# A skewed residual stream, a rewritten first attention and a per-expert gate in a four-layer decoder on eight cores

## The chip, the cores and the metric

One Trainium2 chip, all 8 cores. Four batches of 512 tokens with 128 channels; two cores share a batch and do the same work up to the last layer, where each takes half of the tokens. The metric is the time of one execution in microseconds (us), that of the slowest core.

## The reference, cut to what matters

```
x = x + L0_xattn(LN(x), ctx)      # 16 heads of 8, 77 keys, boolean masks, softmax, output projection
x = x + L0_ffn(LN(x))             # 8 experts; each takes its 128 best tokens of 512 (expert choice):
                                  #   y_e = (silu(x Wg_e) * (x Wu_e)) Wd_e,  out = sum_e gate_e(token) * y_e
x = x + L1_xattn(LN(x), ctx)      # pointer attention over a window of 3 keys, five rules
x = x + L1_ffn(LN(x))             # 6 layers of: x = attn(shift(x)) + x ; x = ff(shift(x)) + x
x = x + L2_xattn ... L2_ffn ... L3_xattn ... L3_ffn      # not touched
```

`shift(x)` gives the upper 64 channels of a token from the token before it (zero for the first); the lower 64 channels stay. `attn` has 16 heads of 64, l2-normed and rotated queries and keys, and a causal window of 32; `ff` is a layernorm, two 341-wide products, gelu and a product back. The stage called L1F here is LN plus these six layers.

## The kernel before

Activations lie transposed in SBUF: 128 partitions are channels, 512 columns are tokens. Each engine runs its own program, and semaphores order them. `X` is the residual between stages. Each of the eight sub-layers begins with a layernorm in two halves: TensorE centres (L117), ScalarE squares (L135), TensorE sums (L122), VectorE adds eps (L140), GpSimd takes the power -0.5 (L145), TensorE spreads it (L129), VectorE multiplies (L150). `keep_warm` (L161) issues products that nobody reads.

**L0X**, the first attention. Scores are made twice. First with queries on partitions in bf16 (`XM_QB`, `XM_KBB`, L267), only for the row maximum, which VectorE reduces (L338); the maxima are turned, split in two bf16 parts, and join the second, f32 product with keys on partitions (L282, L283), whose exponentials go straight into the value product and into one with ones for the sums (L298). VectorE then takes the reciprocal of 128x512 (L351) and multiplies. In the wait VectorE does the preparations of later stages, `l1x_early_vector` and `l1f_early_vector` (L951, L952, after the constants `ROPE` and `BANDS` are loaded).

**L0F**, the experts. `l0f_tensor` runs 16 pairs of gate and up products (L410, L413) while VectorE finds the 128 best tokens of each expert on 8 partitions (L471, L472, 16 rounds). Then the gate is split in three bf16 parts (L473 to L482), spread to all partitions per expert (L430), multiplied onto the 16 hidden tiles `F_H` (L486), and the 16 down products (L424) accumulate in one PSUM bank that is added to X (L488).

**L1F**. The 512 tokens are two halves b = 0 and 1 (`TS` = 256). 12 streams i = 2*layer + b; each has two units u = 2i and 2i+1 of eight heads. Steps of a unit: `P0` to `P5` project (L812, P0 to P3 are q and k tiles, P4 and P5 values), VectorE rotates (L995) and sums squares (L998), `R` is ScalarE's square root, GpSimd adds (L1057) and scales (`K0` to `K3`, L1064), `P6` to `P9` turn (L821). `S0` to `S3` score (L766, VectorE L933, L937), `X` exponentiates (L863), `E` sums (L940), GpSimd normalises (L1045), `T` turns (L776), `C` multiplies values (L793), `D` copies (L873). Steps of a stream: `F0` the output projection (L832) and the first residual add into `Y` (L1010), `F1` to `F3` the layernorm, `F4` to `F6` the two wide products with gelu (L848, L849, L889, L1022), `F7` the product back (L853) and the second residual add (L1026). `N` makes the layer's rotation tables (L958, four multiplies, only on b = 0) and the shifted copy `L_SH` for the projections.

Stream i+2 starts from what F7 of stream i wrote; the stream i+1 of the other half fills the time. The order of steps is a list per engine, `ORDER`, run for i = -2 to 13; the first digit of a step is added to 2i for its unit. Each engine takes its list strictly in order.

`l1f_shift` copies `Y` (columns 1 to 512) into `L_SH` (for N) or `L_SF` (for F0): lower channels as they are (L965), upper channels from one column to the left (L968, or L970 and L971), with the half's edge column kept in `BND` (L967).

Of the kernel before, what the change touches and what calls it, by code (L numbers as in the profile page):

```python
# [60 lines left out]
def build(nc, a, out):  # L61

    with ExitStack() as ctx:
# [130 lines left out]
        def ln2_pool(pool, k, n=T):  # L194
# [39 lines left out]

        MASK_ROW, LO_ROW = 48, 32
        XM_ROWS = c(T, BF16)
        XM_SEL = c(H0, BF16)
        XM_PICK = c(H0 * S2, BF16).rearrange("p (h k) -> p h k", h=H0)
        XM_P = [c(T) for _ in range(8)]
        XM_RC = c(T)  # L240
        XM_CX = c(T)
        HG = [(0, 6), (6, 12), (12, 16)]
        ST_BANKS = [3, 4, 6, 7]
        (l0_set, l0_proj, l0_k, l0_kb, l0_b, l0_v, l0_q, l0_mask, l0_score, l0_max, l0_turn, l0_nmt, l0_st, l0_exp, l0_pv,
         l0_rc, l0_cx, l0_wo) = [sem("l0_" + n) for n in "set proj k kb b v q mask score max turn nmt st exp pv rc cx wo".split()]

        def l0x_tensor(pe):
# [23 lines left out]
            for t in range(NT):
                mm = pe.transpose(PS[0:H0, 5, t * P:(t + 1) * P], XM_NM[:, t, :], IDF[:, :])
            mm.then_inc(l0_turn, 1)

            pe.wait_ge(l0_nmt, 2)
            pe.wait_ge(l0_set, 5)
            for j in range(H0):
                m, s = j // 4, j % 4
                o = PS[0:S2, ST_BANKS[j % 4], :]
                if j >= 4:  # L280
                    pe.wait_ge(l0_exp, j - 3)
                pe.matmul(o, XM_KB[:, 4 * s + m, :], XM_Q, start=True, stop=False)  # L282
                pe.matmul(o, XM_PICK[:, 4 * s + m, :], XM_ROWS, start=False, stop=True).then_inc(l0_st, 1)  # L283
                if m >= 1 and s == 1:
                    l0x_pv(pe, m - 1)
            l0x_pv(pe, 3)
            keep_warm(pe, 11, bank=6)
            for i in range(2):
                pe.wait_ge(l0_cx, i + 1)
                pe.matmul(PS[:, 5 * i, 0:T // 2], L0W[:, 3, :], XM_CX[:, i * T // 2:(i + 1) * T // 2],  # L290
                          start=True, stop=True).then_inc(l0_wo, 1)

        def l0x_pv(pe, m):
            pe.wait_ge(l0_exp, 4 * m + 4)
            for part in range(2):
                for s in range(4):
                    w = XM_ONE[0:S2, m, :] if part else XM_VB[0:S2, 4 * s + m, :]
                    mm = pe.matmul(PS[QW * s:QW * s + QW, 1 + part, :], w, XM_P[(4 * m + s) % 8][0:S2, :], start=m == 0, stop=m == 3)  # L298
            mm.then_inc(l0_pv, 1)

        def l0x_scalar(act):
# [4 lines left out]
            act.wait_ge(l0_set, 2)  # L306
# [431 lines left out]
        def proj_bank(j):  # L738
            return PROJ + j % 2
# [1180 lines left out]
```

## Time and profile before

| what | us |
|---|---|
| median of 3 runs (lowest, highest) | 911.2 (907.64, 914.27) |
| the profiled execution | 909.69 |
| its span on the slowest core, 6 | 907.8 |
| spans of the eight cores | 899.4 to 907.8 |
| mean granted TensorE clock of the cores, share of full | 0.974 to 0.981 |
| TensorE busy | 800.2 (88%) |
| VectorE, ScalarE, GpSimd busy | 593.6, 497.4, 377.0 |
| DMA | 43.85 MB |

The profiled execution is 1.9 us longer than its span; times inside it count from the span's start.

### The profile page before, as it was taken

What the parts mean: (1) busy time and instruction counts of PE and PEld (TensorE: products, weight loads), DVE (VectorE), ACT (ScalarE), POOL (GpSimd) and SP (SyncE); (2) the same over time, 40 slices, a digit from 0 to 9 for tenths busy, and PEclk for the clock granted to TensorE, in tenths of its full rate; (3) what the DMA queues carried; (4) which work ended last, traced back from release to release, by engine and by line L of the source; (5) the groups of instructions that cost most, each with busy time, mean ns of one, the idle gap of its engine ahead of it and who ended that gap; (6) DMA issues with size and microseconds to landing.
All of it is one profiled execution on the core that took longest, in us unless ns stands there. A gap on an engine that the chain in (4) does not pass through costs nothing.

```text
span 907.8 us, 18191 instructions; the slowest of 8 cores (899.4 to 907.8 us)
## 1 busy us (share of the span) xinstructions
PE 800.2 (88%) x7099; PEld 504.0 (56%) x7108; DVE 593.6 (65%) x1196; ACT 497.4 (55%) x894; POOL 377.0 (42%) x468
## 2 busy tenths in 40 slices
PE   6889897689798989888998989798977899988998
PEld 5254365256465656555655656465665644653487
DVE  3428755587878888888878787878732444347544
ACT  2225212477677777767776777677733352125542
POOL 3005302675656565747565666656512400000000
PEclk9989899899999999999999999999969999999999
DMA  7400000022104111311211122102203200400000
GB/s 205 149 1 0 1 1 0 24 69 67 25 25 106 53 25 48 83 53 25 77 54 54 48 64 81 39 26 65 59 2 118 88 1 0 185 1 1 1 1 7
DMA packets 21265, 43.85 MB, mean 48 GB/s; under 512 B 7773, under 2 KB 11068, under 8 KB 20284
## 3 DMA queue, kind: packets, MB, share of 16 engines
q1 hardware_dynamic: 21180, 42.69, 15.9%
q8 instruction: 57, 0.93, 0.4%
q14 instruction: 28, 0.23, 0.1%
HBM read 31.54 MB, written 0.13 MB: 35 GB/s over the span
## 4 chain that ended last, share of the span: by engine, by line
PE 56%; DVE 23%; ACT 11%; issue 8%; POOL 1%; DMA 0%; ACTq 0%; another core or an unknown queue 0%; DVEq 0%; SPq 0%; POOLq 0%
PE PS L812 8%; DVE ARENA L995 5%; PE PS L832 5%; PE PS L1271 5%; PE PS L1266 5%; PE PS L161 5%; ACT ARENA L919 4%; DVE ARENA L998 4%; PE PS L793 3%; PE PS L848 2%; PE PS L117 2%; PE PS L424 2%; PE PS L849 2%; PE PS L282 2%; PE PS L776 2%
## 5 line engine op out<-in xcount | busy, mean ns | idle before, releaser
L812 PE MATMUL PS<-WQKV,ARENA 128*128 128x512 f32 x288 | 153.4, 635 | 28.6 <-issue 14.8
L1057 POOL TENSOR_TENSOR ARENA<-ARENA 128x256 f32<-128x256 f32 x192 | 135.4, 726 | 63.0 <-DVE ARENA L995 63.0
L145 POOL TENSOR_TENSOR LN_R<-LN_S,NHALF 128x2 f32<-128x2 f32 (+1 forms) x32 | 21.3, 676 | 318.2 <-DVE LN_S L140 318.1
L995 DVE TENSOR_TENSOR ARENA<-PS,ARENA 128x1024 f32<-128x1024 f32 x96 | 116.9, 1217 | 21.2 <-ACT ARENA L905 20.3
L1045 POOL TENSOR_TENSOR ARENA<-ARENA 128x384 f32<-128x384 f32 x96 | 80.1, 839 | 99.2 <-DVE ARENA L942 99.1
L1064 POOL TENSOR_TENSOR ARENA<-ARENA 128x512 f32<-128x512 f32 x96 | 98.0, 1043 | 3.6 <-ACT ARENA L898 1.7
L905 ACT ACTIVATE ARENA<-PS 128x512 f32<-128x512 f32 x96 | 57.2, 596 | 60.7 <-PE PS L812 60.7
L812 PEld LDWEIGHTS PS<-WQKV,ARENA 128*128 128x128 f32 x288 | 48.7, 193 | 69.9 <-issue 34.4
L821 PE MATMUL PS<-IDF,ARENA 128*128 128x128 f32 x384 | 62.6, 286 | 19.0 <-POOL ARENA L1064 18.6
L933 DVE TENSOR_REDUCE ARENA<-PS 128x4 f32<-128x384 f32 x96 | 51.5, 537 | 25.3 <-PE PS L766 24.7
L868 ACT ACTIVATE ARENA<-PS 128x512 f32<-128x512 f32 x96 | 56.9, 592 | 18.1 <-PE PS L776 17.2
L135 ACT ACTIVATE LN_Q<-PS 128x256 f32<-128x256 f32 (+1 forms) x32 | 11.9, 372 | 98.8 <-PE PS L117 98.7
L998 DVE TENSOR_REDUCE ARENA<-ARENA 128x8 f32<-128x512 f32 x96 | 64.8, 675 | 0.0
L821 PEld LDWEIGHTS PS<-IDF,ARENA 128*128 128x128 f32 x384 | 41.4, 141 | 39.1 <-POOL ARENA L1064 29.3
L937 DVE TENSOR_TENSOR ARENA<-PS,ARENA 128x384 f32<-128x384 f32 x96 | 53.6, 558 | 10.1 <-DVE ARENA L933 0.5
L940 DVE TENSOR_REDUCE ARENA<-ARENA 128x4 f32<-128x384 f32 x96 | 52.5, 547 | 9.0 <-ACT ARENA L863 8.7
L793 PE MATMUL PS<-ARENA,MOEW 128*64 128x64 f32 x1536 | 57.0, 229 | 0.8 <-ACT ARENA L868 0.8
L793 PEld LDWEIGHTS PS<-ARENA,MOEW 128*64 128x64 f32 x1536 | 50.2, 142 | 12.5 <-ACT ARENA L868 9.6
L161 PE MATMUL PS<-LN_W 128*128 128x128 f32 x418 | 56.6, 287 | 0.0
L919 ACT ACTIVATE ARENA<-PS 128x512 f32<-128x512 f32 x96 | 53.7, 588 | 2.6 <-PE PS L821 2.6
L863 ACT ACTIVATE ARENA<-ARENA 128x384 f32<-128x384 f32 x96 | 50.1, 522 | 9.1 <-DVE ARENA L937 8.2
L161 PEld LDWEIGHTS PS<-LN_W 128*128 128x128 f32 x418 | 53.1, 201 | 2.1 <-issue 1.2
(337 smaller groups left out, 1526.6 us busy)
## 6 DMA issues: line engine op xcount, KB each, us to landing
WQKV<-L1F_qkv SPq DMA_DIRECT2D x12, 768.0 KB, 4.6
MOEW<-MOEW SPq DMA_DIRECT2D x36, 256.0 KB, 3.4
MOEW<-L2F_w SPq DMA_DIRECT2D x2, 2048.0 KB, 11.5
MOEW<-L3F_w SPq DMA_DIRECT2D x2, 2048.0 KB, 12.0
WO<-L1F_wo SPq DMA_DIRECT2D x6, 512.0 KB
W<-L1F_w SPq DMA_DIRECT2D x6, 341.0 KB
MOEW<-MOEW SPq DMA_DIRECT2D x12, 128.0 KB, 3.2
MOEW<-L0F_g SPq DMA_DIRECT2D x1, 1024.0 KB, 8.1
```

Of the source, the lines that this page charges most:

```text
L161: pe.matmul(PS[:, bank, 0:P], CENTER, CENTER, start=True, stop=True)
L793: mm = pe.matmul(PS[half(v), PV_BANK + n, j * TS + t * P + r * QS:j * TS + t * P + (r + 1) * QS], values, L_PK[2 * n + j][:, r, v, t, :], ...
L812: pe.matmul(PS[:, proj_bank(p), :], L_SH[:, t * P:(t + 1) * P], W_QKV[:, g, q, :], start=True, stop=True).then_inc(p_proj, 1)
L821: mm = pe.transpose(PS[:, proj_bank(j), h * P:(h + 1) * P], L_QK[j][:, h * P:(h + 1) * P], IDF[:, :])
L868: act.activation(L_PK[n].rearrange("p r v t n -> p r (v t n)"), PS[:, PT_BANK:PT_BANK + 2, 0:2 * NTS * QS], ACT.Copy).then_inc(p_pte, 1)
L905: act.activation(L_SQ[p % 2], PS[:, proj_bank(p), :], ACT.Square).then_inc(p_sq, 1)
L919: act.activation(dst[:, 4 * g:4 * g + 4, t0:t0 + P], src, ACT.Copy).then_inc(p_tev, 1)
L995: dve.tensor_tensor(L_T12[p % 2].rearrange("p k (h d) -> p k h d", h=8), raw, both, ALU.mult).then_inc(p_t12, 1)
L998: dve.tensor_reduce(L_SS[:, 8 * p:8 * p + 8], L_SQ[p % 2].rearrange("p (h d) -> p h d", h=8), AX, ALU.add).then_inc(p_ss, 1)
L1045: pool.tensor_tensor(seen(n), seen(n), by_query(L_RS[n]), ALU.mult).then_inc(p_nrm, 1)
L1057: ins = pool.tensor_tensor(qk[:, :, v, :], t1[:, :, v, :], t2[:, :, 1 - v, :], ALU.add)
L1064: pool.tensor_tensor(qk, qk, along(L_RN[:, 8 * p:8 * p + 8], DH), ALU.mult).then_inc(p_qk, 1)
```

## The change

Three parts, in one edit.

**Skewed stream.** `Y` becomes [128, 2*(256+1)]. The lower channels of token t of half b stand in column t of the half, the upper channels in column t+1, so that the first 256 columns of a half read as the shifted tokens. `L_SH`, `L_SF` and `l1f_shift` are gone; TensorE reads `Y` itself. Each write into `Y` is now two instructions, one per 64 channels, and two one-column copies keep the edge through `BND`. `N` holds only the tables. `ORDER` is replaced on all four engines.

```diff
-            y = Y[:, 1 + b * TS:1 + (b + 1) * TS]
             if s == 0:
                 dve.wait_ge(p_out, 2 * i + 1)
-                dve.tensor_tensor(y, y, PS[:, 7, 0:TS], ALU.add).then_inc(p_y, 1)
-                dve.wait_ge(p_y, 2 * i + 2)
-                if i:
-                    dve.wait_ge(p_sf, i)
-                l1f_shift(dve, b, 1, L_SF, p_sf)
+                if b:
+                    dve.tensor_copy(before(b), BND[64:P, 1:2])
+                for rows, y in channels(b):
+                    ins = dve.tensor_tensor(y, y, PS[rows, 7, 0:TS], ALU.add)
+                ins.then_inc(p_y, 1)
+                if b == 0:
+                    dve.wait_ge(p_y, 2 * i + 2)
+                    dve.tensor_copy(BND[64:P, 1:2], last(b))
...
-            "pe": "1S0 2P0 2P1 0T2 0C0 0T3 2P2 2P3 1S1 0C1 2P4 2P5 2P6 1S2 2P7 1T0 2P8 1S3 2P9 1T1 3P0 3P1 1T2 1C0 1T3 "
-                  "3P2 1C1 3P3 2F0 3P4 2S0 2F1 3P5 2F2 2S1 3P6 2F3 2S2 3P7 2F4 2F5 2T0 2F6 2S3 3P8 2F7 3P9 2T1",
-            "dve": "1E0 2P1 2P2 2P3 1S1 1S2 1E1 1E2 1S3 1E3 3P0 3P1 3P2 3P3 2F0 2S0 2F2 2S1 2F3 2E0 2S2 2F4 2F5 2E1 2F6 "
-                  "2S3 2F7 2E2 4N 2E3 3S0 4P0",
-            "pool": "2K2 2K3 1X1 1X2 1X3 3P0 3P1 3P2 3P3 3K0 2F2 3K1 3K2 2X0 3K3 2X1 2X2 2X3 4P0 3X0 4P1 4P2 4P3 4K0 4K1",
+            "pe": "2P9 1T1 2S0 3P0 3P1 1T2 1C0 1T3 3P2 1C1 3P3 2F0 2S1 2F1 3P4 2F2 3P5 2F3 2S2 3P6 2F4 3P7 2F5 2F6 2S3 "
+                  "3P8 3P9 2F7 2T0 3S0 4P0 4P1 2T1 2T2 4P2 4P3 3S1 2T3 2C0 2C1 4P4 4P5 3S2 4P6 4P7 3S3 3T0 4P8",
+            "act": "1X3 1T1 3P0 0D1 1T2 3P1 1T3 3P2 1D0 1D1 3P3 3R 2X0 2F1 3P4 3P5 2X1 2F3 2F4 3P6 3P7 2F5 2F6 2X2 3P8 "
+                  "3P9 2X3 2T0 4P0 4P1 2T1 2T2 4P2 4P3 2T3 3X0 4R 4P4 2D0 4P5 3X1 3X2 4P6 4P7 3T0 4P8 4P9",
+            "dve": "1P0 1P1 1P2 1P3 0F0 0S1 0F2 2N 0F3 0S2 0F4 0E0 0E1 0F5 0F6 0S3 0E2 0F7 0E3 1S0 2P0 2P1 2P2 2P3 1S1 "
+                  "1E0 1S2 1E1 1E2 1S3 1E3 2S0",
+            "pool": "3P0 3P1 3P2 3P3 2F2 3K0 3K1 3K2 3K3 2X0 2X1 2X2 4P0 2X3 4P1 4P2 4P3 4K0 4K1 3X0 4K2 4K3 3X1 3X2 3X3",
```

**First attention.** Scores once, in f32, with queries on partitions (TensorE, 4 tiles of 128 queries, 12 heads and then 4); VectorE reduces the maximum and subtracts it in place of the bf16 pass; ScalarE exponentiates; VectorE sums and takes reciprocals; GpSimd normalises 8 heads at a time (the last 8 heads of the last tile VectorE); TensorE turns each head (16 groups of four), ScalarE copies, TensorE multiplies values. `MSK_T` and `PAD_T` and their DMAs are gone. The keys and values of the next attention (`l1x_keys_tensor`) move from L0F to the end of L0X. The preparations stand ahead of the first maximum:

```diff
             dve.tensor_scalar(XM_Q, PS[:, 5, :], L0B[:, 0:1], DK0 ** -0.5, ALU.add, ALU.mult).then_inc(l0_q, 1)
...
             l1x_early_vector(dve)
             l1f_early_vector(dve)
...
+            l0x_shift(dve, 0)
+            l0x_shift(dve, 1)
+            l0x_sums(dve, 0)
+            l0x_shift(dve, 2)
+            l0x_sums(dve, 1)
+            l0x_shift(dve, 3)
+            l1x_weights_vector(dve)
+            l0x_sums(dve, 2)
+            l0x_sums(dve, 3)
```

Part of `l1x_early_vector` goes to GpSimd (`l1x_early_pool`) and to the start of L0F (`l1x_rules_vector`).

**Experts.** The three bf16 parts of the affinity are made before the search ends, on 96 partitions (three groups of 32), and one instruction after the search masks them. The down products follow the gate and up products with a lag of two, each expert into its own bank; ScalarE keeps the first five results, and the gate is multiplied onto the result of each expert, which is added to X at once:

```diff
-            for i in range(N0):
-                dve.wait_ge(f_mid, i + 1)
-                dve.wait_ge(f_bc, i // 2 + 1)
-                dve.tensor_tensor(F_H[i], F_H[i], PS[:, 5 * (i // 2 % 2), :], ALU.mult).then_inc(f_h, 1)
-            dve.wait_ge(f_down, N0)
-            dve.tensor_tensor(X[:, :], X[:, :], PS[:, 1, :], ALU.add).then_inc(x_done, 1)
+            for e in range(NE):
+                if e < NKEPT:
+                    dve.wait_ge(f_kept, e + 1)
+                    dve.wait_ge(f_bc, e + 1)
+                    part = F_O[e]
+                    dve.tensor_tensor(part, part, PS[:, e % 2, :], ALU.mult).then_inc(f_scaled, 1)
+                else:
+                    dve.wait_ge(f_kept, e + 1)
+                    dve.wait_ge(f_down, 2 * e + 2)
+                    part = F_T[e % 2]
+                    dve.tensor_tensor(part, F_GS[e - NKEPT], PS[:, D_BANKS[e % 2], :], ALU.mult).then_inc(f_scaled, 1)
+                dve.wait_ge(f_scaled, e + 1)
+                ins = dve.tensor_tensor(X[:, :], X[:, :], part, ALU.add)
+            ins.then_inc(x_done, 1)
```

The gates are spread from step 10 of the 16 pairs on.

## Rows read from the trace of the kernel before

**Rows 1.** Busy time of each engine by stretch: L0X, L0F, L1F, two streams of it.

```profile
0.00:60.72 60.72, 47.51 (x214) 23.47 (x214) 22.66 (x56) 14.95 (x29) 7.85 (x18) 0.97 0.46 132
60.72:122.35 61.63, 56.64 (x163) 29.76 (x164) 42.02 (x84) 20.88 (x41) 22.04 (x18) 0.89 0.00 0
...
256.86:298.60 41.74, 38.20 (x453) 24.95 (x453) 33.85 (x66) 31.40 (x54) 26.59 (x33) 1.00 0.25 71
298.60:342.06 43.46, 38.19 (x453) 24.93 (x453) 35.50 (x70) 31.40 (x54) 26.83 (x34) 1.00 0.15 41
...
147.31:694.40 547.09, 476.69 (x5464) 310.24 (x5464) 417.23 (x809) 375.00 (x649) 324.53 (x404) 0.98 0.18 49
```

**Rows 2.** Chain that ended last, L1F: start us, us, what.

```profile
256.86 3.47 PE PS L832 x16
260.35 0.43 DVE Y L1010
260.81 0.76 DVE ARENA L965
...
261.99 0.70 PE PS L117 x2
...
275.30 1.11 PE PS L812 x2
...
298.60 3.47 PE PS L832 x16
...
318.76 1.11 PE PS L812 x2
```

**Rows 3.** Instructions of VectorE in order of time, L1F.

```profile
257.52 1.22 DVE L995 TENSOR_TENSOR ARENA<-PS,ARENA 128x1024 f32<-128x1024 f32 x1 [0.15 <-ACT ARENA L905]
...
272.99 0.48 DVE L1026 SCALAR_TENSOR_TENSOR Y<-PS,B,Y 128x256 f32<-128x256 f32 x1 [0.53 <-PE PS L853]
...
274.07 0.29 DVE L965 TENSOR_SCALAR ARENA<-Y 64x256 f32<-64x256 f32 x1
274.37 0.15 DVE L970 COPY ARENA<-BND 64x1 f32<-64x1 f32 x1
274.44 0.75 DVE L971 COPY ARENA<-Y 64x255 f32<-64x255 f32 x1
```

**Rows 4.** GpSimd in order of time, L1F.

```profile
264.16 0.70 POOL L145 TENSOR_TENSOR LN_R<-LN_S,NHALF 128x2 f32<-128x2 f32 x1 [2.74 <-DVE LN_S L140]
...
285.75 4.05 POOL L1064 TENSOR_TENSOR ARENA<-ARENA 128x512 f32<-128x512 f32 x4
```

**Rows 5.** VectorE and GpSimd at once: timeline, then lines (ns min/median/max, first and last start).

```profile
229.07 2.06 DVE L958 TENSOR_TENSOR ARENA<-ROPE,QKS 128x256 f32<-128x256 f32 x4
229.12 1.06 POOL L1045 TENSOR_TENSOR ARENA<-ARENA 128x384 f32<-128x384 f32 x1 [2.71 <-DVE ARENA L942]
...
L958 DVE TENSOR_TENSOR ARENA<-ROPE,QKS x24: 410/418/1050, 147.3 to 573.2; 128x256 f32<-128x256 f32 x24
...
L1161 DVE TENSOR_TENSOR ARENA<-ARENA x2: 481/954/1427, 705.9 to 790.2; 128x308 f32<-128x308 f32 x2
...
L1192 POOL TENSOR_TENSOR SEL<-STACKS x8: 1460/1466/1702, 701.2 to 711.4; 128x768 bf16<-128x768 f32 x8
```

**Rows 6.** L0X: the load of `BANDS` (duration ns, start, landing) and the maxima.

```profile
L1642 SPq DMA_DIRECT2D BANDS<-c_bands x1: 691/691/691, 12.4 to 12.4; - x1
...
DMA to landing us min/median/max: 14.7/14.7/14.7
...
19.30 6.00 DVE L338 TENSOR_REDUCE ARENA<-PS 128x6 f32<-128x462 f32 x12 [1.79 <-PE PS L268]
```

**Rows 7.** Chain that ended last, L0F.

```profile
69.96 0.96 PE PS L410 x2
...
103.66 3.78 PE PS L424 x4
...
118.18 3.45 PE PS L424 x8
```

More of the change, by code:

```diff
@@ L235, in build @@
[L235 to L240, printed above, removed]
-        XM_CX = c(T)
[L242 to L245, printed above, removed]
+        XM_L = [c(H0 * S2).rearrange("p (h k) -> p h k", h=H0) for _ in range(NT)]
@@ L286, in l0x_tensor @@
[L286 to L299, printed above, removed]
+            pe.wait_ge(l0_mask, 2)
@@ new lines, in build, with l0f_gate @@
+        f_logit, f_sub, f_exp, f_aff, f_turn, f_bc, f_gu, f_silu, f_up, f_mid, f_down, f_vec, f_topk, f_rest, f_parts, f_kept, f_scaled = [
+            sem("f_" + n) for n in "logit sub exp aff turn bc gu silu up mid down vec topk rest parts kept scaled".split()]
+        TOPK_DONE = 4 + 2 * (CAP // 8) + 1
+        def l0f_gate(pe, e):
+            if e == 0:
+                pe.wait_ge(f_topk, TOPK_DONE)
+            elif 2 <= e < NKEPT + 2:
+                pe.wait_ge(f_scaled, e - 1)
+            elif e >= NKEPT + 2:
+                pe.wait_ge(f_kept, e - 1)
+            pe.matmul(PS[:, e % 2, :], F_SEL[:, e:e + 1].to_broadcast([P, P]), F_GB, start=True, stop=True).then_inc(f_bc, 1)
@@ L593, in l1x_early_vector, with l1x_weights_vector @@
-            pre.step(dve.tensor_reduce(A_REL, A_T[0][:, 0:NT, :], AX, ALU.add))
+                dve.tensor_tensor(A_OH[:, w * NT:(w + 1) * NT, :], over(IOTA[:, :], NT), along(A_IX[:, w, :], S2), ALU.is_equal).then_inc(a_vec, 1)
+        def l1x_weights_vector(dve):
+            dve.wait_ge(a_we, 1)
+            dve.tensor_reduce(A_WM[:, 1:2], A_W, AX, ALU.add).then_inc(a_vec, 1)
+            dve.wait_ge(a_vec, 5)
+            dve.reciprocal(A_WM[:, 2:3], A_WM[:, 1:2]).then_inc(a_vec, 1)
+            dve.wait_ge(a_vec, 6)
+            dve.tensor_scalar(A_W, A_W, A_WM[:, 2:3], None, ALU.mult).then_inc(a_we, 1)
@@ new lines, in l1x_early_pool @@
+        def l1x_early_pool(pool):
+            pre = Steps(pool, a_pre)
+            pool.wait_ge(l1x_loaded, 16 * 6)
+            pre.step(pool.tensor_copy(A_PTR, PTR_I[:, :]))
+            pre.step(pool.tensor_copy(A_IDS, IDS_I[:, :]))
+            for w in range(3):
+                pre.step(pool.tensor_scalar(A_IX[:, w, :], A_PTR, float(w), float(S2 - 1), ALU.add, ALU.min))
+                pre.step(pool.tensor_scalar(A_IX[:, w, :], A_IX[:, w, :], 0.0, None, ALU.max))
+            pool.wait_ge(a_vec, 4)
+            pre.step(pool.tensor_tensor(A_T[0][:, 0:NT, :], A_OH[:, 0:NT, :], over(A_IDS, NT), ALU.mult))
@@ L923, in l1f_vector @@
             l1f_tables(dve, 0)
-            ln2_vector(dve, LN_L1F, X, Y[:, 1:T + 1])
+            for i, at in halves(T):
+                ln_vector_rs(dve, LN_L1F + i, bank=1 + i, **at)
+            for i in range(NS):
+                dve.wait_ge(ln_bc, LN_L1F + i + 1)
+                dve.wait_ge(ln_kept, LN_L1F + i + 1)
+                for rows, y in channels(i):
+                    ins = dve.tensor_tensor(y, LN_C[rows, i * TS:(i + 1) * TS], PS[rows, 1 + i, 0:TS], ALU.mult)
+                ins.then_inc(ln_out, 1)
             dve.wait_ge(ln_out, LN_L1F + 2)
+            dve.tensor_copy(before(1), last(0)).then_inc(p_pre, 1)
             dve.wait_ge(p_y, 1)
@@ L1025, in l1f_ff_vector @@
                 dve.wait_ge(p_out, 2 * i + 2)
-                dve.scalar_tensor_tensor(out=y, in0=PS[:, 6, 0:TS], scalar=B2[:, 0:1], in1=y,
-                                         op0=ALU.add, op1=ALU.add).then_inc(p_y, 1)
+                if b:
+                    dve.tensor_copy(before(b), BND[64:P, 0:1])
+                for rows, y in channels(b):
+                    ins = dve.scalar_tensor_tensor(out=y, in0=PS[rows, 6, 0:TS], scalar=B2[rows, 0:1], in1=y, op0=ALU.add, op1=ALU.add)
+                ins.then_inc(p_y, 1)
+                if b == 0:
+                    dve.wait_ge(p_y, 2 * i + 3)
+                    dve.tensor_copy(BND[64:P, 0:1], last(b))
         def l1f_pool(pool):
```

412 lines of the change are left out of this document (256 added, 156 removed), and 2 rows, old and new, of the table ORDER.

## The prediction

> **What bounds the kernel now.** I read the busy time by stretch first [rows 1]. L1F takes 547.09 of the span's 907.8 us, so a saving per stream there counts some ten times; L0X (60.72) and L0F (61.63) count once. In L1F no engine is full: in a stream of 41.74 us TensorE is busy 38.20, VectorE 33.85, ScalarE 31.40, GpSimd 26.59. The rest is waiting inside a cycle, so the second view is the chain of waits [rows 2]. A stream has two legs. From the start of F0 (256.86) to the next unit's P0 (275.30) it is 18.44 us; from that P0 to the next F0 (298.60) 23.30. In the following stream the first leg is 20.16 (298.60 to 318.76) and the second again 23.30 (to 342.06, where that stretch ends [rows 1]). The odd leg holds the four table multiplies of N: 20.16 - 18.44 = 1.72 us. The streams alternate between 41.74 and 43.46, ten intervals between the 12 streams' F0 at this pace, five of each, and a last one without the next unit's projections. The third view is VectorE in order of time, to see what the shifts cost where they stand.
>
> **Skewed stream, F0.** From the first add (260.35) to the centring product (261.99) it is 1.64 us [rows 2]: add 0.43, L965 0.76, edge and upper copies. After: two adds over 64 channels. Work runs along columns, so each costs what the whole did, 0.43; two are 0.86, with the handover 0.05 and, on b = 1, the edge copy 0.15 ahead [rows 3]: about 0.95. Saves 0.7.
>
> **Skewed stream, F7 and N.** From the second add (272.99 [rows 3]) to P0 (275.30 [rows 2]) it is 2.31 us: add 0.48, sums of another unit, L965 0.29, L970 0.15, L971 0.75. After: 2 x 0.48 and 0.05 to 0.15, about 1.05, and P0 is free. TensorE has T0 and S0 ahead of P0 in its list, about one us, which lies beside those adds. Saves 1.2. That the halves don't overlap I take from the same rows: L970, which starts at partition 64, begins only at 274.37, as L965, from partition 0, ends (274.36); L971, from 64 again, begins at 274.44 before L970 ends at 274.52. The Trainium skill ("VectorE: DVE Perf Modes", section "Two Vector instructions with no wait between them") says that an instruction whose operands start in another group of 32 partitions than the one before starts only when all earlier ones have finished. By that rule, the trace agrees; it speaks against the change, as adds that overlapped like L970 and L971 (0.08) would make each pair that much cheaper.
>
> **The lists.** Of the 1.9 us saved I take 0.6 back. GpSimd's list now has 2F2 ahead of 3K0, and all four K behind it; 3K0 therefore waits for the layernorm even when its own root is ready, and who waits for that is TensorE's 3P6. ScalarE's has 3R 2X0 2F1: the exponential and its change of table stand ahead of the layernorm's square. Bounds: 0 (all hidden beside TensorE's 38.20 of 41.74 [rows 1]) to 1.4 us. I followed each engine's list by hand with durations of such rows and found the leg from F1 to F7 about 0.7 longer and the leg from P0 to F0 unchanged. So 1.3 saved per stream, 10 x 1.3 = 13 us.
>
> **The tables.** N moves between F2 and F3, where VectorE waits for GpSimd's power and TensorE's spread; the 1.72 us would vanish there. But what does GpSimd do then? The power, 0.70 us, and straight after it the four K, 4.05 us without a gap [rows 4]. And L958 reads two tensors from SBUF. Where a GpSimd instruction ran beside it, one L958 took 1050 ns against a median of 418, and GpSimd's L1045 took 1.06 [rows 5]. With a whole queue on GpSimd the one case is L1161: 1427 ns against 481 inside L1192's eight back-to-back instructions, one of which took 1702 against 1466 [rows 5]: the two take turns, an instruction each. The Trainium skill ("SBUF", section "Who interferes with whom") calls this an exclusive lock of a port pair that VectorE and GpSimd share; by it whoever is second waits for the whole instruction. So: table 1 runs (0.42), the power waits for it (0.3) and runs 0.7, table 2 (0.4), K0 1.0, table 3 0.4, K1 1.0, table 4 0.4. That is 0.42 + 0.7 + 0.4 + 1.0 + 0.4 + 1.0 + 0.4 = 4.3 us, and F3's multiply is queued behind it on VectorE; it would have been ready 1.6 us after F2. The cost is 2.7 us in place of 1.72, so +1.0 in five streams: +5 us. Bounds: +0.2 in place of 1.72 if there were no exclusion (-7.6 us), and if GpSimd kept the port through all four K, 4.8 in place of 1.72 (+15 us). I take the turns, since L1161 is the nearest row.
>
> **The rest of L1F.** In the fill unit 0's scores no longer wait behind unit 1's projections: about -1.5. The last residual add becomes four of 64 channels, the first layernorm's output four halves: +0.7 and +0.3, against the first N's shift. Last stream: -0.5. L1F in all: -13 + 5 - 1.5 + 0.5 = -9 us.
>
> **L0X.** The new order has `l1f_early_vector` ahead of the first maximum on VectorE, and it waits for `BANDS`. This is issued at 12.4 and lands 14.7 later, at 27.1 [rows 6]; two loads less ahead of it may make it 26.2. Before, that wait stood behind the whole maximum and cost nothing; now every shift of the attention is queued behind it, where scores could be had by 18. From 27 on VectorE sets the pace. Twelve maxima over 4 x 1232 elements took 6.00 us, 1.5 a tile; the subtraction by L995 (1024 in 1.22 [rows 3]) 1.4 a tile; sums by the same pace 1.6 and reciprocal and waits 0.15. So 4 x 2.9 + 4 x 1.75 + 0.6 (weights) + 0.7 (the last eight heads) = 19.9: 46.9. Behind it come, estimated where no row is named, GpSimd's last normalisation (616 elements at 4.05 / 4 per 512 [rows 4]: 1.25), four turns with copies 3.5, VectorE's copy 0.7, values 0.5, the moved keys 0.9 on TensorE and 0.8 on ScalarE ahead of the last context copy, that copy 0.4, projection 0.7, add 0.5: 9.3, so 56.2. TensorE idles while VectorE waits, so its clock will be at 1.2 GHz in part: +1. L0X ends at 57.2 in place of 60.72: -3.5. Bounds: all at the low level, when the f32 scores (four passes of 462 columns) come too late, 63; no clock loss and the load at 26.2, 54.
>
> **L0F.** The gate work behind the search (L473 to L482) and the serial down products go. TensorE becomes the bound: 32 gate and up products and 16 down products at 3.45 / 4 = 0.86 [rows 7], 41.4, and, estimated, eight gates in bf16 at a quarter of that, 1.8, the turned affinities 0.5, and 0.8 of waiting for the search, which still takes the 16 rounds of the same width, at step 10. From 69.8 [rows 7] that is 114.3, then multiply 0.7 and add 0.7: 115.8 in place of 122.35. TensorE no longer pauses, so the stretch at the low clock (four in 3.78 us for two products [rows 7]) goes too; it is in this sum. VectorE's eight multiplies and eight adds (0.7 each, 11 us from 98) lie beside TensorE's last 16; the adds read two tensors of SBUF and meet GpSimd as above, up to 1 us each, and one stall of a gate may show: +0.5. So -6.
>
> **Sum.** -9 - 3.5 - 6 = -18.5 on the profiled 909.7, 891.2. The median of the runs is 1.5 above the profiled one: 892.7, so 893.
>
> **The rivals.** (a) The tables hide: no exclusion worth its name, 893 - 12.6 = 880. For it: the power is a small instruction, and K0 may come late. Against: rows 5. Chance 0.2. (b) GpSimd keeps the port through the K, or L0X stays at the low clock all through: +10 or +6, 899 to 903. Chance 0.17. (c) The lists are better than I found, nothing of the 0.6 is lost and the leg from P0 to F0 shortens by 0.7: 893 - 13 = 880, with (a) as well 867. Chance 0.08. (d) Slower than before: the square of 2F1 sits behind 3R on ScalarE, and 3R behind VectorE's 3P3. In my walk R frees F1 within 0.1 us of F1's own data, so every further us that VectorE's four P take past F0's end is a us of period. If the P come 3 us late (their squares are in turn queued behind 1T2, 1T3 and 0D1 on ScalarE), that is 10 x 3 = 30: 923. It decides at about 1.9 us per stream. For it: no slack; against: VectorE's P now stand together, without other steps between. Chance 0.06. (e) The shifts weren't in the way and TensorE's queue is the bound, so that L1F stays as it was: 902. Against: 3.5 us of each stream TensorE isn't busy. Chance 0.07.
>
> **How the numbers follow.** Forecast 0.42, (a) 0.2, (b) 0.17, (c) 0.08, (d) 0.06, (e) 0.07. The range reaches from (a) and the upper half of (c), 873, to (b), 904; what is left out is (d) and the far end of (c). The forecast's own range is 886 to 899. 1% (9 us, about what a measurement of this kernel can tell from no change) is at 902.1: faster 0.81 (the forecast, (a), (c), most of (b)), the same 0.13 ((e), the rest of (b)), slower 0.06.
>
> **What would show it.** In the profile after, the distance from one output projection F0 to the next: 40.4 us in streams without tables, 43.1 with. The table multiplies spread over some 4 us with GpSimd's scalings between them and two of them near 1400 ns; if all four take 420, (a) is right. VectorE idle from about 18 to 27 in L0X, ended by nothing that computes. The end of L0X at 57, that of L0F 55.6 us later. It would be wrong if the period is above 42, if the first maximum starts before 25, or if TensorE waits in L0F after the search.

## The result, and the profile after

Eight cores, three rounds beside the kernel before: the changed kernel took 910.65 us in the median of four runs (900.18 to 948.34), the kernel before 912.07 (907.64 to 914.27). Executions in which one die ran at a lower clock, as happened with both kernels, are left out from here on (919.99 and 948.34 of the changed kernel, and most of the first four experiments, which are therefore compared by the stages of their other cores); the changed kernel's other two took 900.18 and 901.31. The ratio to the kernel before is 0.990, 95% interval 0.986 to 0.994. The forecast was 893 us, its range 873 to 904, and faster by 2%; measured was 1% faster. The profiled execution took 901.31, its span 899.5 on core 6 (888.4 to 899.5 over the cores), and the mean granted clock fell from 0.974 to 0.981 down to 0.958 to 0.971. All spans got shorter and all clocks lower: that is the first thing to see.

Busy time by stretch, core 6 after: L0X, L0F, L1F, then L2X and L2F, and two streams of L1F. They answer to [rows 1]; below them the two stretches of the kernel before for L2X and L2F. The columns behind the length are busy time and instructions of TensorE, its weight loads, VectorE, ScalarE and GpSimd, then granted clock, DMA share and GB/s.

```profile
0.00:58.04 58.04, 43.05 (x288) 27.94 (x288) 26.39 (x50) 17.93 (x38) 16.67 (x27) 0.93 0.47 137
58.04:116.24 58.20, 54.24 (x155) 28.68 (x156) 41.01 (x88) 25.92 (x49) 24.74 (x21) 0.92 0.00 1
141.20:676.55 535.35, 474.18 (x5464) 309.33 (x5464) 413.48 (x792) 377.13 (x649) 323.15 (x404) 0.97 0.18 50
676.55:700.00 23.45, 20.39 (x96) 16.18 (x96) 5.54 (x11) 4.65 (x10) 15.11 (x16) 0.72 0.58 199
700.00:772.80 72.80, 71.77 (x197) 37.13 (x199) 29.69 (x69) 24.82 (x38) 1.38 (x2) 0.91 0.00 1
288.32:329.75 41.43, 37.92 (x453) 24.66 (x453) 35.13 (x68) 31.53 (x54) 26.73 (x34) 1.00 0.16 43
329.75:370.85 41.10, 37.85 (x453) 24.66 (x453) 33.24 (x64) 31.61 (x54) 26.43 (x34) 1.00 0.27 72
```

```profile
694.40:712.42 18.02, 14.80 (x96) 11.37 (x96) 5.71 (x11) 4.54 (x10) 14.61 (x16) 1.00 0.66 259
712.42:781.00 68.58, 67.61 (x196) 33.31 (x198) 29.94 (x68) 24.71 (x38) 1.79 (x3) 0.98 0.00 0
```

On core 6 L1F ends at 676.55 in place of 694.40, 17.9 us earlier; 18.5 had been forecast. Then L2X, whose code is the same instruction for instruction, takes 23.45 us in place of 18.02, and L2F 72.80 in place of 68.58: 9.65 us are given back in two stages that the edit doesn't touch. Over all cores (medians, before and after): L0X 61.7 and 58.1, L0F 58.7 and 57.4, L1F 545.6 and 535.0, L2X 18.0 and 23.4, L2F 68.6 and 72.7; L1X (25.0), L3X (13.0) and L3F (111.6) are the same.

The chain of waits through the layernorm of L2X shows where the time goes. After:

```profile
676.59 2.07 PE PS L117 x4
...
682.72 1.92 PE PS L161 x8
684.63 1.71 PE PS L129 x8
```

And the same products of the kernel before:

```profile
694.45 1.13 PE PS L117 x4
...
697.78 1.00 PE PS L161 x8
698.78 1.07 PE PS L129 x8
```

The same eight products took 1.92 us against 1.00: TensorE ran them at 1.2 GHz, and before at 2.4. Slices of 5 us, after:

```profile
680.00:685.00 5.00, 5.00 (x23) 4.48 (x22) 0.32 (x2) 1.68 (x3) 2.70 (x3) 0.50 1.05 347
...
700.00:705.00 5.00, 4.96 (x19) 4.60 (x20) 0.92 (x5) 1.32 (x4) 0.95 (x2) 0.50 0.00 0
705.00:710.00 5.00, 5.00 (x29) 4.96 (x28) 0.85 (x2) 0.00 (x0) 0.43 (x1) 0.60 0.02 5
```

before, in the same two stages:

```profile
695.00:700.00 5.00, 5.00 (x40) 4.52 (x39) 0.85 (x4) 2.89 (x7) 2.25 (x3) 1.00 0.71 246
...
715.00:720.00 5.00, 5.00 (x40) 4.80 (x39) 0.92 (x3) 0.00 (x0) 1.13 (x2) 1.00 0.00 0
```

In 5 us TensorE got through 19 to 29 products in place of 40, busy all the time in both. A column of busy time can't show this; the granted clock (the third from the end) does.

Inside L1F the streams run at 41.43 (with tables) and 41.10 us (without) from F0 to F0, on every core and in every stream, in place of 43.46 and 41.74. The forecast was 43.1 and 40.4.

### The profile page after: what moved, and what is told of

Same layout as the page of the kernel before. It is cut to its first block, busy times and chain, and to the rows that moved or that the text cites. A ratio compares the mean times of both kernels' runs of the same rounds, so it can differ in the third digit from the quotient of the medians.

```text
span 899.5 us, 18319 instructions; the slowest of 8 cores (888.4 to 899.5 us)
## 1 busy us (share of the span) xinstructions
PE 800.6 (89%) x7165; PEld 515.1 (57%) x7174; DVE 592.1 (66%) x1176; ACT 507.8 (56%) x911; POOL 387.2 (43%) x480
## 4 chain that ended last, share of the span: by engine, by line
PE 51%; DVE 23%; issue 9%; ACT 7%; POOL 6%; DMA 2%; SPq 1%; DVEq 0%; POOLq 0%; ACTq 0%
PE PS L972 7%; DVE ARENA L1147 6%; PE PS L161 5%; PE PS L1431 5%; PE PS L1426 5%; PE PS L952 5%; POOL ARENA L1224 2%; PE PS L1008 2%; DVE ARENA L1150 2%; PE PS L935 2%; PE PS L1009 2%; POOL ARENA L1217 2%; DMA BANDS<-c_bands 2%; PE PS L981 2%; PE PS L129 2%
## 5 line engine op out<-in xcount | busy, mean ns | idle before, releaser
L972 PE MATMUL PS<-WQKV,Y 128*128 128x512 f32 x288 | 152.2, 630 | 11.1 <-DVE ARENA L1147 6.4
L972 PEld LDWEIGHTS PS<-WQKV,Y 128*128 128x128 f32 x288 | 47.2, 191 | 50.6 <-issue 22.5
L981 PE MATMUL PS<-IDF,ARENA 128*128 128x128 f32 x384 | 59.3, 288 | 12.2 <-ACT ARENA L1079 8.1
L1105 DVE TENSOR_TENSOR ARENA<-PS,ARENA 128x384 f32<-128x384 f32 x96 | 53.6, 558 | 10.4 <-DVE ARENA L1101 0.9
L161 PE MATMUL PS<-LN_W 128*128 128x128 f32 x396 | 59.5, 306 | 0.0
L161 PEld LDWEIGHTS PS<-LN_W 128*128 128x128 f32 x396 | 56.1, 220 | 1.5 <-issue 0.4
L935 PE MATMUL PS<-IDF,ARENA 64*128 64x64 f32 x768 | 45.0, 237 | 13.5 <-ACT ARENA L1028 12.9
L981 PEld LDWEIGHTS PS<-IDF,ARENA 128*128 128x128 f32 x384 | 42.8, 144 | 23.9 <-POOL ARENA L1224 17.9
L935 PEld LDWEIGHTS PS<-IDF,ARENA 64*128 64x128 f32 x768 | 32.1, 139 | 41.9 <-issue 25.5
L952 PE MATMUL PS<-ARENA,MOEW 128*64 128x64 f32 x1536 | 55.1, 230 | 0.7 <-ACT ARENA L1028 0.7
```

Source lines behind the costliest of these rows:

```text
L161: pe.matmul(PS[:, bank, 0:P], CENTER, CENTER, start=True, stop=True)
L935: mm = pe.transpose(PS[:, PT_BANK + r, sub(c, QS)], L_P[n][half(r), c // NTS, c % NTS, :], IDF[half(r), half(r)])
L952: mm = pe.matmul(PS[half(v), PV_BANK + n, j * TS + t * P + r * QS:j * TS + t * P + (r + 1) * QS], values, L_PK[2 * n + j][:, r, v, t, :], ...
L972: pe.matmul(PS[:, proj_bank(p), :], tokens(i % NS)[:, t * P:(t + 1) * P], W_QKV[:, g, q, :], start=True, stop=True).then_inc(p_proj, 1)
L981: mm = pe.transpose(PS[:, proj_bank(j), h * P:(h + 1) * P], L_QK[j][:, h * P:(h + 1) * P], IDF[:, :])
```

## The experiments

The theories that were told apart: the low clock behind L1F comes from the end of the new L1F (1) or from elsewhere (2, 3); how L0X is bound (4, 5); where a stream's saving comes from (6, 7, 8). A table of L2X and L2F stands behind the last experiment.

**l1f_only.** The kernel before with the new L1F and its lists alone; L0X and L0F are old.

> Only the skewed stream and its lists are put into the kernel before; L0X and L0F stay as they were. Theory 1 (the new L1F hands TensorE over at the low clock level): L1F about 535 us, and L2X again 23 to 24 us in place of 18.0, L2F 4 us longer, granted clock near 0.5 over most of the 30 us around the start of L2X; time about 12 - 9.5 = 2.5 us under the kernel before. Rival 2 (what was given back comes from the changes in L0X and L0F, or from nothing in L1F): L2X 18.0 and L2F 68.6 as before; time 12 us under it, ratio 0.987.

On cores 0, 1, 4, 5, 6 and 7 L1F took 529.4 to 535.7, L2X 19.6 to 23.4 in place of 18.0, L2F 66.9 to 72.8. What was given back comes with the new L1F: rival 2 falls. Three cores had only 1.6 us more in L2X, and 68.6 in L2F, though TensorE's last wait ahead of L2X was the same 2.99 us on all of them.

**drain_warm.** The changed kernel with products that nobody reads in the waits of the last stream and behind F7.

```diff
             elif s == 1:
+                if i == UNITS // 2 - 1:
+                    keep_warm(pe, 5)
                 pe.wait_ge(p_y, 2 * i + 2)
...
             through_units("pe", attend, ...)
+            keep_warm(pe, 14)
```

(2, 5, 6 and 5 more ahead of F2, ahead of and behind F3 and ahead of F7.)

> The changed kernel, with 37 products that nobody reads in TensorE's waits of the last stream, after its F0 up to the layernorm of L2X, where no other unit's work fills them (gaps of 0.5 to 3.0 us). Theory 1: the low clock at the start of L2X comes from these gaps; with them filled the clock is 1.00 from 685 on, L2X is 18 to 18.5 us again and L2F 68.6, time 8 to 9.5 us under the changed kernel, ratio to the kernel before near 0.980. Rival 3 (the low level has another cause, further back or in L2X itself): L2X stays at 23 to 24, time equal to the changed kernel or up to 1 us above it for the added products.

L2X took 18.0 us on seven cores and 18.5 on the eighth: theory 1, as far as L2X goes. In L2F cores 1 and 4 came to 66.9 and core 3 to 72.4, so it isn't settled by this alone.

**before_add4.** The opposite: the good kernel made bad. Only the last residual add of L1F is cut in four, as the skewed layout needs.

```diff
-            dve.tensor_tensor(X[:, :], X[:, :], Y[:, 1:T + 1], ALU.add).then_inc(x_done, 1)
+            for b in range(NS):
+                for rows in (slice(0, 64), slice(64, P)):
+                    at = slice(b * TS, (b + 1) * TS)
+                    ins = dve.tensor_tensor(X[rows, at], X[rows, at], Y[rows, 1 + b * TS:1 + (b + 1) * TS], ALU.add)
+            ins.then_inc(x_done, 1)
```

> The kernel before, with only its last residual add of L1F made in four instructions of 64 channels and 256 tokens in place of one. Theory 1a (the longer wait at the end of L1F by itself makes the low clock carry into L2X): add 1.7 us in place of 0.7, L2X 19.6 to 23.4 in place of 18.1, L2F 67 to 72.8, in all 3 to 9 us slower. Theory 1b (the low level comes from the last stream's waits as a whole and where they fall; one more us isn't it): L2X 18.1 and L2F 68.6 as before, 1 us slower.

Ratio to the kernel before 1.012 (1.008 to 1.015), 920.59 against 911.12. TensorE's last wait ahead of L2X on core 0, before and with four adds:

```profile
689.86 1.13 PE L117 MATMUL PS<-X,LN_W 128*128 128x256 f32 x4 [1.31 <-DVE X L946]
```

```profile
690.74 1.56 PE L117 MATMUL PS<-X,LN_W 128*128 128x256 f32 x4 [2.33 <-DVE X L949]
```

The wait is 1.02 us longer, and L2X and L2F of that core are:

```profile
690.70:714.30 23.60, 20.21 (x96) 15.72 (x96) 5.86 (x12) 4.65 (x10) 15.10 (x16) 0.73 0.54 198
714.30:786.40 72.10, 71.15 (x196) 36.57 (x198) 29.65 (x68) 24.81 (x38) 1.38 (x2) 0.92 0.00 0
```

The same on all eight cores (23.4 to 23.6 and 72.1 to 72.3). Theory 1a holds for this kernel: one us more of waiting cost 9 us behind it. It is shown without any other part of the change.

**warm_end.** The changed kernel with the 14 products behind F7 alone.

> The changed kernel, with 14 products that nobody reads in TensorE's last wait of L1F alone, behind F7. If that wait alone carries the low level into L2X, L2X is 18.1 to 19 as with all 37 products; if the earlier waits count, the clock is still at 1.2 GHz when L2X starts and L2X takes 20 to 23.5.

It took 893.21. L2X is 18.0 to 18.1 on all eight cores; core 0:

```profile
672.30:690.40 18.10, 14.90 (x99) 11.40 (x97) 5.76 (x13) 4.55 (x10) 14.65 (x16) 1.00 0.75 258
690.40:759.00 68.60, 67.64 (x196) 33.26 (x198) 29.95 (x68) 24.72 (x38) 1.77 (x3) 0.98 0.00 0
```

So in the changed kernel that one wait, 3.00 us long before it was filled, carries the low level into L2X:

```profile
676.59 2.07 PE L117 MATMUL PS<-X,LN_W 128*128 128x256 f32 x4 [3.00 <-DVE X L1116]
```

L2F is 68.6 on five cores, 66.9 on two, 72.8 on one.

**half_early.** No product added; the first half's two adds are made in a wait of the last stream.

```diff
                 ln_vector_out(dve, LN_BLOCKS + i, L_XC, TS)
+                if i == UNITS // 2 - 1:
+                    dve.wait_ge(p_y, 2 * i + 1)
+                    l1f_residual(dve, 0)
```

(The end of L1F keeps the other two adds.)

> The changed kernel, with only the first half's two adds of the last residual add moved ahead, into a wait of the last stream; no product is added. TensorE's last wait ahead of L2X becomes 2.15 us in place of 3.0 (1.2 + 0.5 in the kernel before, 2.3 to 2.7 in the one with four adds). If the length of that one wait decides, L2X is 18.1 to 19.7 here and L2F 68.6 or less; if it stays 23.5 with 72, the other waits of the last stream (its layernorm, its gelu) hold the clock down too.

896.85 us. L1F and L2X together 556.4 (median) against 558.4, of which 0.86 is the shorter wait; L2X began at 1.2 GHz (0.50 to 676 and 0.53 to 681 on core 0), then had 1.00, and took 21.9 us on seven cores and 23.1 on one. L2F came to 68.6 on the seven and 72.5 on the one. Neither of the two expected outcomes came whole: half a cure. At 2.13 us of wait L2X is still slow, with the last stream's other waits before it.

**before_warm.** The control: the same fill in the kernel before, with 6 products at the end.

> The kernel before, with the same products in the waits of its last stream (29 of them). Its L2X was 18.1 and can't gain; the low stretch at the end of its last stream (0.50 to 0.66 for some 15 us) and the one in L2F go: last stream 1 to 2 us shorter, L2F 66.9 in place of 68.6, time 2 to 4 us less, ratio 0.996 to 0.998. So the fill is worth 9 us to the changed kernel and 3 to the one before; like against like the change is worth some 17.

It got slower: ratio 1.003 (1.001 to 1.005). The expectation fell. L2X took 18.6 to 18.9 and L2F 72.1 to 72.3 on all eight cores. Core 0:

```profile
663.79 0.69 PE L776 MATMUL PS<-IDF,ARENA 64*128 64x64 f32 x8 [1.33 <-ACT ARENA L879]
...
676.37 1.28 PE L161 MATMUL PS<-LN_W 128*128 128x128 f32 x10
```

```profile
665.00:670.00 5.00, 3.99 (x67) 3.49 (x64) 0.00 (x0) 1.48 (x4) 0.00 (x0) 0.50 0.02 3
...
675.30:706.00 30.70, 27.96 (x187) 23.43 (x186) 9.23 (x21) 8.51 (x17) 13.54 (x16) 1.00 0.42 152
...
710.00:715.00 5.00, 5.00 (x23) 4.82 (x23) 0.32 (x2) 1.31 (x4) 1.38 (x2) 0.50 0.00 0
```

The expected low stretch at the end of L1F has two parts. The long one (661.6 to 675.3) lies ahead of the first added product, at 676.37, so this fill could not reach it; it stands behind waits of up to 1.33 us in the last unit's attention. The short one (681.2 to 684.7 in the kernel before) is gone. The third was not expected: from 706.0 the level is 1.2 GHz for 10.2 us, at the end of L2X and in L2F. TensorE had been busy for 27.96 of the 30.7 us ahead of it. The kernel before kept 2.4 GHz from 684.7 to 715.4, with TensorE busy for 25.11 us of it, across the same waits at the end of L2X (0.69, 0.69 and 0.84 us). Filling waits is no rule, then: in the changed kernel the fill of one wait gave 7 to 8 us, here the fill of six cost 2 to 3. A fill of the end alone was not tried here.

**bands_late.** The changed kernel; on VectorE `l1f_early_vector` goes from ahead of `l0x_shift(dve, 0)` to ahead of the last residual add of L0X.

> The changed kernel, with the preparation that waits for the constants BANDS (one memset, one cast) moved on VectorE from ahead of the first maximum of L0X to ahead of its last residual add. Theory 4 (that wait sets the start of the maxima, and VectorE the pace behind it): the first maximum starts near 19 in place of 26.9, L0X ends 5 to 7 us earlier, at 51 to 53. Rival 5 (TensorE's scores or ScalarE and GpSimd set the pace as soon as VectorE doesn't wait): L0X ends only 2 to 3 us earlier. If the clock at the border of L1F and L2X is a matter of where in time it falls, L2X may also change; that would be seen in the stage times apart.

L0X ends at 47.0 to 53.4 (median 48.2) against 58.1: 10 us, more than the 5 to 7 expected; theory 4 holds and rival 5 falls. Core 5, VectorE's first maximum:

```profile
16.44 1.11 DVE L378 TENSOR_REDUCE ARENA<-PS 128x12 f32<-128x924 f32 x1
```

It stood at 26.79 on core 6 of the changed kernel (rows below). I had counted only the wait that the profile showed; but the landing of a load had made the start of the whole pipeline independent of how early the layernorm was done, and that slack came back too. In the changed kernel the scaling of the queries (L404) started at 12.95 to 16.77 by core and the first maximum at 25.60 to 28.04, not in step with it; here the maximum follows 3.1 to 4.4 us behind L404. How much of the 10 us shows therefore depends on how early the layernorm is done: in the two executions of together and together5 below, the medians of L0X are 50.0 and 49.7, a gain of 8.

**old_order.** The changed kernel with the four old lists.

> The changed kernel with the four lists of steps of the kernel before. The skewed stream stays. Theory 6 (the prediction's: the shifts were on the path twice a stream, 0.7 and 1.2 us, whatever the lists): distance from F0 to F0 39.8 us without tables and 41.6 with (tables where they were, 1.7 us), shorter than the 41.1 and 41.4 of the new lists on the mean of both, 40.7 to 41.3. Rival 7 (P0 stands behind T0 and S3 of the old lists, so the 1.2 us at F7 are not had, and the lists bring what tables gain): about 41.0 and 42.8, L1F some 7 us longer than with the new lists. The drain differs too: if L2X is 18.0 here and the last stream no sparser, the low clock comes from the new lists and not from the four half adds.

41.06 without tables and 43.18 with, in some streams 44.13 to 45.50 (granted clock 0.92 in the one of 45.50). Core 1:

```profile
287.45:330.63 43.18, 38.22 (x454) 24.91 (x453) 35.00 (x69) 31.44 (x54) 26.63 (x33) 1.00 0.15 41
330.63:371.69 41.06, 38.08 (x453) 24.90 (x453) 32.90 (x64) 31.42 (x54) 26.55 (x33) 1.00 0.26 73
```

Theory 6 falls, rival 7 had 41.0 and 42.8. Under the old lists the skew saves 0.69 and 0.28 us a stream, not 1.9. VectorE of core 1, behind F7:

```profile
346.73 0.98 DVE L1183 SCALAR_TENSOR_TENSOR Y<-PS,B,Y 64x256 f32<-64x256 f32 x2
347.74 0.55 DVE L1108 TENSOR_REDUCE ARENA<-ARENA 128x4 f32<-128x384 f32 x1
...
348.43 0.52 DVE L1108 TENSOR_REDUCE ARENA<-ARENA 128x4 f32<-128x384 f32 x1
...
349.19 0.56 DVE L1101 TENSOR_REDUCE ARENA<-PS 128x4 f32<-128x384 f32 x1
...
350.33 1.21 DVE L1147 TENSOR_TENSOR ARENA<-PS,ARENA 128x1024 f32<-128x1024 f32 x1
```

Between the second add and the first rotation of the next unit VectorE has two sums and a score step queued, 2.6 us without a gap. P0's product started earlier (1.66 us behind the start of F7's first write, in place of 2.31), but VectorE took its result only 0.3 us earlier (3.76 behind it, in place of 4.07).

The second question, which part slows L2X, got neither answer: with the four adds and the wait of 2.99 us, but the old lists, L2X took 19.6 and L2F 68.6 on five cores, and 23.1 to 23.2 and 72.4 on three.

**lists_no_skew.** The kernel before with the new lists; the shifted copy behind F7 as a step of its own.

> The kernel before (shifted copies, no skew, its own L0X and L0F) with the four new lists; the copy for the projections stands behind F7 on VectorE, the tables between F2 and F3. With the three other cases this makes a square: shift or skew, old or new lists. If the skew saves the predicted 1.9 us per stream under the new lists, F0 to F0 is 43.0 without tables and 43.3 with. If it saves only what it did under the old lists (0.69 and 0.29), 41.8 and 41.7. In between: the wait at F7 counts and that at F0 doesn't (42.3), or the other way round (41.8).

41.34 and 41.98 on every core; the sum of a pair, 83.32, is less than with any of the values expected.

```profile
295.78:337.76 41.98, 37.77 (x453) 24.65 (x453) 35.50 (x70) 31.59 (x54) 26.72 (x33) 1.00 0.16 42
337.76:379.10 41.34, 37.78 (x453) 24.66 (x453) 33.40 (x66) 31.59 (x54) 26.43 (x33) 1.00 0.26 72
```

It completes the square (F0 to F0, without and with tables):

| | shifted copies | skewed |
|---|---|---|
| old lists | 41.74, 43.46 | 41.06, 43.18 |
| new lists | 41.34, 41.98 | 41.09, 41.43 |

Over a pair of streams the change saves 2.68 us. Old lists to new saves 1.88 without the skew and 1.72 with it; the skew saves 0.96 under the old lists and 0.80 under the new.

The new lists also touch what follows. With the single add and the last wait as short as in the kernel before (1.31 us), three cores took 19.6 to 19.7 in L2X, and two others 18.9 to 19.0 in L2X and 71.9 to 72.0 in L2F. So a part of the loss can come without the longer wait.

**tables_back.** The changed kernel with `2N` behind `0F7 0E3` on VectorE's list.

> The changed kernel with the four table multiplies N moved back on VectorE's list, from between F2 and F3 to behind F7. The prediction had the hidden place cost 2.7 us and the old one 1.72: then streams with tables come to about 1 us less here than there. Theory 8 (in the hidden place they cost 0.34, GpSimd's power and scalings don't get in their way): with tables 42.8 to 43.2 in place of 41.43, without 41.09 as there.

Without tables 41.10; with them 42.12 to 43.62 on core 0 and 42.95 to 45.33 on core 6, where the longest had the clock at 0.92 to 0.96. The hidden place is worth 1.8 us a stream in the mean of core 0's five. The prediction had it the other way round, 1 us dearer than the old place.

**together, together5.** The changed kernel with bands_late, drain_warm and half_early.

> The changed kernel with the BANDS preparation late, TensorE's waits of the last stream filled with products that nobody reads, and the first half's share of the last residual add (two of four adds) made while the last stream waits for its first wide product. Sum from the stages of the single experiments: L0X 48 in place of 58 (-10), L2X 18.1 in place of 23.4 (-5.4), L2F 67 to 70 in place of 72.8 (-3 to -6), the adds -0.8; slowest core near 878 to 882 in its span, 880 to 883 in all, ratio to the kernel before 0.967 to 0.975. Rival: what is saved early comes back as a low clock in L0X or L0F (there TensorE waits more), then L0X and L0F together are 108 or more and the ratio is 0.98.

885.06 us profiled, 883.89 the next, a little above the 880 to 883 expected. L0X ended at 47.0 to 55.3, L0F at 104.1 to 113.5. The rival was half right: on four of eight cores the two came to more than 108, with a low clock later in L0X or in L0F. L2X took 18.7 us on six cores (19.0 and 19.2 on the others) and not 18.1. Again with five rounds:

> The same kernel as in the run together, for an interval: 882 to 886, ratio 0.970 to 0.976 to the kernel before.

883.66 us in the median of five (883.07 to 889.81), ratio 0.972 (0.968 to 0.976): faster than both kernels.

Stages over the eight cores, and TensorE's last wait ahead of L2X (us):

| kernel | last wait | L2X | L2F |
|---|---|---|---|
| before | 1.31 | 18.0 | 68.6 |
| changed | 3.00 | 19.7 to 23.5, six over 23 | 66.9 to 72.8, five over 72 |
| before_add4 | 2.33 | 23.4 to 23.6 | 72.1 to 72.3 |
| before_warm | filled | 18.6 to 18.9 | 72.1 to 72.3 |
| lists_no_skew | 1.31 | 18.0 to 19.7 | 68.6, two at 72 |
| old_order | 3.00 | 19.6, three at 23.1 to 23.2 | 68.6, three at 72.4 |
| tables_back | 3.00 | 19.5 to 19.7 on six, 20.5, 23.8 | 68.6 on six, 71.9, 72.5 |
| half_early | 2.13 | 21.9, one 23.1 | 68.6, one 72.5 |
| warm_end | filled | 18.0 to 18.1 | 66.9 to 68.6, one 72.8 |
| together5 | filled | 18.7 | 66.9 on four, 70.0 to 71.7 on four |

The length of the wait alone doesn't order the column: at 3.00 us L2X took from 19.5 to 23.8. Within the changed kernel core 4 had the same wait as the others, but the level came back to 2.4 GHz at 676.8, 3.4 us after L1F's end, and on core 6 at 688.6, 12 us after it. L2X of core 4:

```profile
673.42:693.03 19.61, 16.45 (x96) 12.68 (x96) 5.71 (x11) 4.65 (x10) 14.61 (x16) 0.91 0.67 238
```

## Why the forecast missed, step by step

**Behind L1F: the step that failed.** The sum took every stage behind L1F over from the kernel before. Core 6 was right to 0.6 us at the end of L1F, and lost 9.65 behind it. The edit made the last wait of L1F longer (3.00 us against 1.31: a copy of the edge, two adds in place of one at F7, four in place of one at the end; the four adds I had priced at +0.7, the pair at F7 in the stream's sum), and before_add4 shows that one us there is enough, warm_end that filling it takes L2X back to 18.0. I had priced the wait at its own length, and what it does to the clock behind L1F at nothing. With this wait filled the kernel takes 893.21, which is the forecast's number, though with other errors that cancel: that is luck. The new lists may have a share of their own (lists_no_skew lost 1.6 us, or 4.3, on five cores at the old wait). What stays open is why the level falls and rises where it does: equal waits cost 1.6 us in L2X on one core and 5.4 on another, and in before_warm the level fell where the kernel before, less busy, kept it. The Trainium skill ("TensorE: Matmul & The Clock Gate", Part 1, on the HAM clock gate) says that "the default state is throttled, and activity releases the throttle". The lengthened wait, and the 14 products that kept the level up, agree with that; the fall at 706.0 in before_warm, behind a stretch with more activity than in the kernel before, isn't explained by it.

**Sum to the end of L1F.** -17.9 on core 6, but it was the slowest of the kernel before and had one stream of 45.10. Over all cores it is -12.6 to -17.9, median -14.5, against -18.5 forecast. So I was less right than core 6 alone tells, above all in L0F.

**L1F.** Forecast -9; -11.7 on core 6: ten intervals -15.0 (of which 1.6 are the stream of 45.10), fill +0.3, the last two legs +3.0. I had -8, -1.5 and +0.5. Two errors of opposite sign hide in this. The skew was worth 0.8 per pair of streams, not 3.8: at F7 VectorE's own queue comes late next (old_order), and at F0 TensorE has P4 and S0 ahead of F1 (chain of old_order; read there, not tried by itself). I had asked when P0's input is ready, and not who takes P0's output. The lists bring 1.7 to 1.9 per pair, where I took 1.2 off: they put the tables into a wait.

**Tables.** Forecast 2.7 in place of 1.72; it was 0.34. VectorE after, then GpSimd:

```profile
294.81 0.16 DVE L140 TENSOR_SCALAR LN_S<-PS 128x2 f32<-128x2 f32 x1 [0.57 <-PE PS L122]
294.89 2.28 DVE L1129 TENSOR_TENSOR ARENA<-ROPE,QKS 128x256 f32<-128x256 f32 x4
297.20 0.42 DVE L150 TENSOR_TENSOR ARENA<-LN_C,PS 128x256 f32<-128x256 f32 x1
```

```profile
295.05 0.83 POOL L145 TENSOR_TENSOR LN_R<-LN_S,NHALF 128x2 f32<-128x2 f32 x1 [3.19 <-DVE LN_S L140]
295.85 4.22 POOL L1224 TENSOR_TENSOR ARENA<-ARENA 128x512 f32<-128x512 f32 x4
```

The four took 2.28 us and not 4.3. Three ran ahead of and beside the power: at two columns it held nobody up, where I had let the power wait for table 1 and table 2 for the power. Only the fourth met K0. The line of all 24 shows it:

```profile
L1129 DVE TENSOR_TENSOR ARENA<-ROPE,QKS x24: 418/419/1265, 141.2 to 543.5; 128x256 f32<-128x256 f32 x24
```

So the exclusion of [rows 5] is real (1265 against 419 ns), but it met one table, not three, as it had before. By the Trainium skill ("SBUF", "Who interferes with whom"), which calls it an exclusive lock for the length of an instruction, the 1265 are right, and the trace agrees there. It doesn't agree at the power: tables 2 and 3 took 419 and 418 ns while it ran (295.05 to 295.88), and the measurement decides. Rival (a) was the nearest case here.

**The leg from P0 to F0.** I had it unchanged at 23.30; it is 23.71 (347.14 to 370.85) and 23.87 in the other. Its chain now runs over GpSimd's queue, where the scalings K and the normalisations X take turns:

```profile
357.14 1.40 POOL ARENA L1224 x2
...
359.14 0.83 POOL ARENA L1205
359.97 2.01 POOL ARENA L1224 x2
361.97 0.79 POOL ARENA L1205
```

By this chain GpSimd, the least busy engine, bounds the leg, as the lists put it between ScalarE's root and TensorE's turns; no run changed it by itself.

**L0X.** Forecast 57.2, idle from 18 to 27, -3.5. It was 58.04, idle from 18.99 to 26.42 (7.43 us), -2.7 on core 6 and -3.5 in the median:

```profile
26.42 0.06 DVE L1122 MEMSET Y<- 64x1 f32 x1 [7.43 <-DMA BANDS<-c_bands]
...
26.79 1.11 DVE L378 TENSOR_REDUCE ARENA<-PS 128x12 f32<-128x924 f32 x1
```

This step was right within a us, and bands_late shows the wait from the other side: it costs 8 to 10 us.

**L0F.** Forecast -6, a stage of 55.6; -3.4 on core 6 and -1.3 in the median. From the first product of the experts to the end it took 47.9 us on all eight cores, where the sum had 46.5. The layernorm ahead of it took 10.3 us on core 6 (granted clock 0.55) against 9.1 before; over the cores it was 6.1 (core 7, clock 1.00) to 10.4, and before 6.1 on six cores and 9.1 on two, core 6 among them. So most of the miss in the median is again the clock at the border of two stages, here of L0X and L0F, where I had taken core 6's layernorm over from the kernel before. The other part is a latency that I left out. Behind the last up product (chain, core 6):

```profile
111.10 0.60 ACT ARENA L541
111.69 0.50 ACT ARENA L542
...
112.26 1.28 POOL ARENA L573
...
113.58 1.14 PE PS L490 x2
```

ScalarE's two and GpSimd's one stand between the last up product and its down product, 2.5 us in which the chain isn't on TensorE, and 1.6 more behind step 13 where ScalarE copies a gate. I had summed TensorE's work and taken it for full; that TensorE waits there after the search was one of the prediction's own signs of being wrong. This part was read from the chain, not tried by itself.

## What to carry to other kernels

An edit at the border of two stages is priced with the granted clock on both sides of it: 1.02 us more of waiting cost the kernel before 9 us in stages that the edit left alone, and filling such a wait in the changed kernel gave 7 to 8 back. The price can't be read off the wait's length, as 3.00 us cost 1.6 us in L2X on one core and 5.4 on another. A fill has to be tried each time: six filled waits made the kernel before 0.3% slower. A copy taken off the path is worth what the next queue leaves of it (0.8 of 3.8 us here), so follow the consumer's queue, not the input's readiness; and look for what is ahead of the first wait on an engine, as two small instructions that needed a late load cost 8 to 10 us.

## What the runs showed of the hardware that I had not expected

- All eight cores of before_add4 gave 23.4 to 23.6 us for a stage of 18.0, almost without scatter. In the changed kernel the same stage took 19.7 to 23.5 by core, with the same wait of 3.00 us ahead of it.
- The same stream of the same program took 43.18 us most times and 45.50 in some, at a mean clock of 0.92 (old_order); tables_back had one of 45.33. Under the new lists, at 41.43 and 41.10, the changed kernel had no such stream on any core.
- Multiplies with both operands in SBUF ran beside GpSimd's power at their usual 419 ns; the power took 0.83 in place of 0.70.
